# Moving the first part's state sums between the last projections, and redistributing the last part's gates between DVE and GpSimd

### What is the reference?

```python
x = x + cross_attention(layernorm(x), ctx_768)          # 16 heads of 64
x = x + ssm(layernorm(x))
x = x + ffn(layernorm(x))                               # fp6 blocks of 32, out = xd @ wd.T + bias

def ssm(x):                       # one chunk of 64 tokens here; 256 channels d, 64 states n
    xn = x * rsqrt(mean(x * x) + eps) * norm_w
    delta_lo, Bs, Cs = split(xn @ x_proj_w.T)
    dt = softplus(delta_lo @ dt_proj_w.T + dt_proj_b)
    for t in range(64):
        h = exp(dt[t] * A) * h + dt[t] * Bs[t] * xn[t]  # h is [256, 64]
        y[t] = sum over n of h * Cs[t]
    return (y + xn * D) @ out_proj_w.T
```

### Which lines change?

The diff does four things. The sums of part 0 are spread: chunk 0 goes ahead of the transpose of the last attention tile, chunk 1 is cut into a half ahead of the last output projection and a half behind it, and chunks 2, 3 and 4 stay between `project` and `dtx_cols`. The four transposes of the FFN weight (`fw`) move from among the last projections to between those sums, and use PSUM bank 4 where they used bank 1; ScalarE copies them out after its softplus. In the last part, DVE gates chunks 0, 1 and 7, the first two between scans, and GpSimd chunks 2 to 6; before, GpSimd gated 0 to 3 and DVE 4 to 7, all after the last scan. Some waits follow from that.

```diff
 def gate_on_dve(p, i):
-    return p == LAST and i >= 4
+    return p == LAST and i in (0, 1, 7)
...
-    fw_ps, c_ps, out_ps, var_ps, fT_ps = bank[1], bank[4], bank[5], bank[6], bank[1]
+    fw_ps, c_ps, out_ps, var_ps, fT_ps = bank[4], bank[4], bank[5], bank[6], bank[1]
...
             tail(LAST, "dta", 5)
-            for i in range(4):
+            for i in range(2, 7):
                 tail(LAST, "gate", i)
...
-            tail(LAST, "fw", 0)
             tail(LAST, "square", 0)
             tail(LAST, "rc_rep", 0)
             tail(LAST, "b_high", 0)
             tail(LAST, "rsqrt", 0)
             tail(LAST, "scale", 0)
             tail(LAST, "softplus", 0)
+            tail(LAST, "fw", 0)
...
             tail(LAST, "dtx_low", 0)
-            for i in range(NCH[LAST]):
+            tail(LAST, "scan", 0)
+            tail(LAST, "scan", 1)
+            tail(LAST, "gate", 0)
+            tail(LAST, "scan", 2)
+            tail(LAST, "gate", 1)
+            for i in range(3, 8):
                 tail(LAST, "scan", i)
-            for i in range(4, 8):
-                tail(LAST, "gate", i)
+            tail(LAST, "gate", 7)
...
                 if name == "fw":
                     pe.wait_ge(s_fwq, QUANT_OPS)
-                    pe.wait_ge(s_ptL, NG * TILES)
+                    pe.wait_ge(s_last_oT, 1)
...
+                        if i == 3:
+                            pe.wait_ge(s_wdT, 1)
                         wait(pe, s_scan[p], i + 1 - U_BANKS)
...
-                if name == "reduce":
+                if name == "reduce_high":
+
+                    h, g, s = chunk(p, i)
+                    pe.matmul(red_ps[p][h], ident[:], dA[p][:, h, s.start + 256 // n:s.stop], start=False, stop=False)
+                if name in ("reduce", "reduce_low"):
...
                     if p < LAST and i == 0:
-                        pe.wait_ge(s_wdT, 1)
+                        pe.wait_ge(s_ptL, NG * TILES)
...
-                    for s0 in range(s.start, s.stop, per):
+                    for s0 in range(s.start, s.stop if name == "reduce" else s.start + per, per):
...
             project_out(last - 1)
+            tail(0, "reduce", 0)
+            transpose_o(last)
             tail(0, "u", 5)
-            transpose_o(last)
             tail(0, "u", 6)
-            tail(LAST, "fw", 0)
             project_v(last)
             tail(0, "u", 7)
+            tail(0, "reduce_low", 1)
             project_out(last)
+            tail(0, "reduce_high", 1)
             tail(LAST, "project", 0)
-            for i in range(4):
-                tail(0, "reduce", i)
+            tail(0, "reduce", 2)
+            tail(LAST, "fw", 0)
+            tail(0, "reduce", 3)
+            tail(0, "reduce", 4)
             tail(LAST, "dtx_cols", 0)
-            tail(0, "reduce", 4)
             tail(0, "reduce", 5)
```

### Where does the old version spend its time?

The page is one execution under the profiler, slowest core; times in us unless marked ns, Lnnn a source line. Parts: engine busy times, 40 slices in busy tenths (PEclk is TensorE's granted clock), DMA queues, the critical chain, the costliest instruction groups (busy, mean ns, idle before and its releaser), DMA issues.

```text
span 160.9 us, 3491 instructions; the slowest of 8 cores (158.3 to 160.9 us)
## 1 busy us (share of the span) xinstructions
PE 143.7 (89%) x969; PEld 128.3 (80%) x969; DVE 94.5 (59%) x214; ACT 76.2 (47%) x217; POOL 62.4 (39%) x87
## 2 busy tenths in 40 slices
PE   5855999899999999999999999799998999987642
PEld 5745898798898999999989998698878888876520
DVE  1264744758638528649456538459765616996541
ACT  3133058875655754444643458296123529920110
POOL 5047034680400300000022569986663999900000
PEclk9985599999999999999999999999985589999965
DMA  3999999900000000000000800000000350000000
GB/s 83 228 276 310 294 334 231 177 20 0 4 0 0 6 0 0 4 4 0 0 4 6 256 1 4 0 2 2 4 0 0 89 176 4 0 0 0 4 4 16
DMA packets 6289, 10.23 MB, mean 64 GB/s; under 512 B 925, under 2 KB 3902, under 8 KB 6142
## 3 DMA queue, kind: packets, MB, share of 16 engines
q1 hardware_dynamic: 6270, 10.00, 22.8%
HBM read 9.92 MB, written 0.08 MB: 62 GB/s over the span
## 4 chain that ended last, share of the span: by engine, by line
PE 62%; issue 8%; ACT 7%; DVE 6%; POOL 5%; DMA 4%; SPq 3%; POOLq 0%; DVEq 0%; ACTq 0%
PE bank L1305 11%; PE bank L1286 7%; PE bank L1307 5%; DMA decay<-wq 4%; PE bank L1265 4%; PE bank L1356 3%; PE bank L1271 3%; PE bank L1274 3%; PE bank L1268 3%; PE bank L1275 3%; POOL decay L415 3%; ACT decay L750 3%; PE bank L1451 2%; PE bank L1339 2%; PE bank L1342 2%
## 5 line engine op out<-in xcount | busy, mean ns | idle before, releaser
L1305 PE MATMUL bank<-rows,ptH 128*128 128x386 f32 (+1 forms) x104 | 34.0, 378 | 0.7 <-DVE qpL L945 0.7
L959 DVE TENSOR_REDUCE cmax<-bank 128x1 f32<-128x384 f32 (+2 forms) x32 | 18.1, 566 | 14.7 <-PE bank L1275 14.6
L721 ACT ACTIVATE ptH<-bank 128x384 fp32r<-128x384 f32 (+1 forms) x32 | 16.4, 518 | 21.2 <-PE bank L1286 21.1
L1307 PE MATMUL bank<-rows,ptL 128*128 128x194 f32 (+1 forms) x104 | 26.2, 252 | 0.0
L970 DVE TENSOR_TENSOR ptL<-bank,ptH 128x384 fp32r<-128x384 f32 (+1 forms) x32 | 18.7, 586 | 11.7 <-ACT ptH L721 11.6
L1305 PEld LDWEIGHTS bank<-rows,ptH 128*128 128x128 f32 (+1 forms) x104 | 19.6, 189 | 1.1 <-issue 0.9
L1076 DVE TENSOR_TENSOR_SCAN state<-decay,bank 128x512 f32<-128x512 f32 x16 | 18.6, 1205 | 2.5 <-PE bank L1436 1.4
L1307 PEld LDWEIGHTS bank<-rows,ptL 128*128 128x128 f32 (+1 forms) x104 | 19.9, 191 | 0.0
L1451 PE MATMUL bank<-decay,ident 128*128 128x256 f32 x64 | 18.5, 433 | 0.5 <-DVE decay L1081 0.5
L713 ACT ACTIVATE prob<-bank,nmax 128x384 f32<-128x384 f32 (+2 forms) x32 | 17.3, 593 | 0.7 <-DVE nmax L963 0.6
L1286 PE MATMUL bank<-ident,prob 128*128 128x128 f32 (+1 forms) x104 | 16.6, 275 | 0.0
(11 more groups left out here) (245 smaller groups left out, 279.0 us busy)
## 6 DMA issues: line engine op xcount, KB each, us to landing
decay<-wq SPq DMA_DIRECT2D x4, 256.0 KB, 7.2
decay<-wk SPq DMA_DIRECT2D x4, 256.0 KB, 7.5
wo_s<-wo SPq DMA_DIRECT2D x1, 1024.0 KB, 9.4
bcr<-bc_scratch SPq DMA_DIRECT2D x2, 512.0 KB, 4.8
ct<-bc_scratch SPq DMA_DIRECT2D x2, 512.0 KB, 5.2
state<-ctxT SPq DMA_DIRECT2D x4, 192.0 KB, 6.2
bcr<-ctx SPq DMA_DIRECT2D x2, 288.0 KB, 9.3
state<-ctxT SPq DMA_DIRECT2D x2, 256.0 KB, 5.3
```

Of the source, the lines that this page charges most:

```text
L721: act.activation(ptH[i % PT_BUFS][:, 0:n, :], pt_of(t, g)[:, 0:n * P].rearrange("p (n q) -> p n q", n=n), ACT.Copy).then_inc(s_ptH, 1)
L959: ins = dve.tensor_reduce(cmax[:, t % 2, c:c + 1], bank[c][:, 0:n], AX.X, ALU.max)
L1305: pe.matmul(o_of(t)[:, 0:RW], ptH[i % PT_BUFS][0:m, k, :], rows[0:m, k0 + k, :], start=k0 + k == 0, stop=False)
L1307: last = pe.matmul(o_of(t)[:, 0:RH], ptL[i % PT_BUFS][0:m, k, :], rows[0:m, k0 + k, 0:RH], start=False, stop=k0 + k == KT - 1)
```

### How fast was the old version?

| | |
|---|---|
| median of 3 runs | 163.78 us (161.41 to 164.13) |
| the profiled execution | 162.5 us; span of its slowest core, core 1, 160.9 us |
| spans of the 8 cores | 158.3 to 160.9 us |
| mean granted TensorE clock | 0.915 (core 1) to 0.955 (core 7) |
| busy, TensorE matmul | 143.7 us, 89% of the span |
| busy, DVE | 94.5 us, 59% |
| busy, ScalarE | 76.2 us, 47% |
| busy, GpSimd | 62.4 us, 39% |

### What was predicted before the run?

TensorE, at half clock before the dt*x transposes, was taken to set the pace near the change. Earlier transposes (3.2 us) plus the end (1.1 us) take 4.3 us off 163.8: 159.5 us, range 157.0 to 162.3.

### Faster or slower?

The edit cost 2.3% of the run time.

| | before | after |
|---|---|---|
| median | 163.17 us (161.41 to 164.13, 4 runs) | 165.61 us (165.55 to 166.1, 4 runs) |
| ratio, with 95% interval | | 1.0229 [1.0181, 1.0276]: slower; whether by over 2%, the interval leaves open |
| spans of the 8 cores | 158.3 to 160.9 us | 162.4 to 164.5 us |
| granted clock over the span | 0.915 to 0.955 | 0.904 to 0.952 |
| TensorE matmuls, busy | 143.7 us | 144.8 us |

What follows compares the result with a forecast made beforehand.

Steps and rivals of the forecast that it cites:

- 1.1 us from the last part's gates: At the end, after the last scan: fewer DVE gates and sums left, booked as 1.1 us off the time.
- the sums in the idle stretches hold the clock there: Before the dt*x transposes: sums of chunk 0 and halves of chunk 1 fill two TensorE idle stretches, perhaps keeping the clock up.
- 127.5 to 128.5 forecast: Time in us of the dt*x transposes if the fill keeps the clock up, some 3 to 4 us earlier than 131.35.
- held mostly: Assumption behind the booked gain: TensorE's clock is kept up by the fill, but not on every core.
- the 3.2 us: Gain booked for the earlier dt*x transposes, with the clock held mostly but not on every core.
- strongest way to the other side: Low clock merely arrives later, over the u matmuls and their sums, stretching them some 3 us: about 165.5 us; slower 0.06.
- dt*x becoming the limit: Ahead of the transposes: with projections and sums quicker, dt*x itself, about 0.7 us earlier than before, sets their time.
- these decays would end about 2 us earlier: Scalar decays behind GpSimd's decays end about 2 us earlier, which takes back part of the transposes' gain.
- the two DVE gates between scans: Last part: two DVE gates placed between scans cost some 1.4 us there, while GpSimd's five at 1.24 keep step.
- one gate with two sums is left: After the last scan, one gate and two sums instead of four DVE gates and four sums: about 1.2 us less.

### Why was the prediction wrong?

The forecast was 159.5 us, 4.3 us faster: 3.2 us because dt*x is transposed earlier, with TensorE's clock mostly held, and 1.1 us from the last part's gates (states times C). The kernel became 2.3% slower, 165.61 us.

**The main cause is TensorE's clock in the last part.** Before, the granted clock fell to 0.50 among the small projections, at 120 to 130 us on the slowest core. The change removes that fall and brings another: it falls at 132 to 134 us on every core and stays low until 142 to 147 us. There TensorE runs the last `u` matmuls (the input of the scans) and the last part's sums (of the gated states), and the chain of waits to the end goes through them. One sum took about 2.05 us in place of 1.1, and the last ended at 151.38 us on the slowest core, where it had ended at 148.04. Filling TensorE's waits with nine matmuls of no use kept the clock at 1.00 on all cores from 124 to 150 us and took the kernel from 1.0229 to 0.9972 of before: by these ratios the low clock costs some 2.6%, about 4.2 us. The forecast fails without it too: with the clock held the whole change gains 0.3%, which is not clear of zero, and not 2.6%. The steps below say where the rest went.

**Right: the sums in the idle stretches hold the clock there.** The transposes of dt*x came at 128.16 us, within the 127.5 to 128.5 forecast, 3.2 us earlier than before, and the first scan 3.3 us earlier. This compares the slowest cores; the median core's transposes came 1.8 us earlier.

**Failed: that the clock, once held, stays held.** The forecast took the clock "held mostly" and booked the 3.2 us through to the end. But sums moved forward are sums taken from later. From the transposes on TensorE used to be busy almost without a break; now it waited 0.60 us for dt*x, 0.75 us for its low half and 0.68 us for a seed (the state that part 0 hands on) from GpSimd, and was busy 1.55, 1.26, 1.74 and 1.27 us in four stretches of 2 us. After them the clock fell. Whether the missing sums or TensorE's own earlier arrival opened these waits, no run separates. The forecast had this as its strongest way to the other side, with 165.5 us, and gave all slower outcomes a chance of 0.06. It had listed the waits of the path (dt*x becoming the limit) without asking what TensorE does in them. Moving the sums alone, with the old gates, gave 1.0175 of before; with five matmuls of no use in the waits, 0.9873, which is 160.5 us.

As a page of the Trainium skill has it (TensorE: Matmul & The Clock Gate, What's actually happening), the lower rate is the default and activity releases it. The traces agree in that matmuls which compute nothing kept the clock at 1.00; it knew only 0.50 and 1.00 apart from stretches in which it changed.

**Mis-sized: the 3.2 us.** With the sums moved, the old gates and the clock held, the first scan began 3.10 us earlier than before, but the last sums ended only 1.93 us earlier, at 146.11 against 148.04 us. The last scan waited 1.26 us for ScalarE's decays, which also came only 1.93 us earlier (140.07 against 142.00). The forecast had said that these decays would end about 2 us earlier and that this takes back part, and still booked 3.2.

**Mis-sized: the two DVE gates between scans.** The forecast gave them 1.4 us together; they took 1.07 and 2.59. Coming 3 us earlier, they meet GpSimd's last decays and its first gate. GpSimd suffers as well: its last two decays took 2.46 us, not 2.00. With the sums left where they were, GpSimd was idle on seven cores when each of the two gates began, and they took 0.67 us each; on the eighth core the first gate met a decay of GpSimd and took 1.51 us. The new gates alone made the kernel 1.005 of before. So the two parts of the change get in each other's way. The late gates took all of the 3.3 us lead of the scans: the last scan ended at 143.41 us, as before. With the clock held, it took 16.07 us from the first scan to the end of the last sums with the new gates and 15.05 with the old, so the new gates cost 1.0 us, because the last part's sums wait for the fourth scan. In the kernel as changed this is hidden behind TensorE's half speed.

The Trainium skill (SBUF — State Buffer, Who interferes with whom) says that a DVE instruction with two SBUF inputs contends with a GpSimd instruction that reads SBUF, and that one with at most one, outside the 2-port modes, does not. The trace agrees: the gate has two, and went from 0.67 to 2.59 us; the scan takes one input from PSUM, and five in a row took 5.65 us, mostly beside GpSimd's gates.

**Failed: "one gate with two sums is left", 1.2 us less at the end.** The gain is nothing, also at full clock. With the new gates alone it took 13.90 us from the first scan to the end of the last sums, and before 13.88. TensorE begins the last part's eight sums only behind a matmul that needs the fourth scan, which the two gates delay. In a row the eight take about 7.6 us at full clock (139.96 to 147.58 us), and now they, and no longer the gates, set the end. In the kernel as changed they were 10.5 us long, from 140.88 us.

### What carries over to other kernels?

Work moved into an idle stretch of TensorE leaves a hole where it stood, and the hole can cost the clock at a worse place: after each such move, read the waits behind it, not only the clock where the work went. Where the clock falls in front of work that sets the end, a few matmuls of no use in the waits are a cheap test of whether it matters, and here they were worth 2.6% and 3%. Before a lead is booked through to the end, look at the inputs from other engines that do not come earlier by as much. Before a DVE operation with two SBUF inputs is moved forward in time, look at what GpSimd does at the new time.

### What did the runs show of the hardware that was not expected?

The granted clock stayed at 0.50 on the slowest core from 134 to past 146 us, with TensorE busy 2.00 of every 2 us; before the change the low stretch on the slowest core was about 10 us, and on core 0 about 3.4 us (123.3 to 126.7), with TensorE as busy. A short wait is thus not paid for by its own length: 2 us of waits in sum were followed by over 12 us at half rate. It also sets cores of one run apart: with the changed kernel and five matmuls of no use, two cores began their first scan at 129.5 us; the one whose clock held ended its last sums at 145.6 us, and the other, whose clock fell, at 147.2.
